# Routed rows of 130 numbers, added in DRAM one unit at a time

**Trace summary.** How to read it: one execution, slowest core, us unless ns; L and a number is a source line. 1 busy time by engine, 2 the same in 40 slices (tenths; PEclk the granted TensorE clock), 3 DMA queues, 4 the chain that set the end, 5 groups by cost and what they waited for, 6 DMA issues and landing times.

```text
span 1135.4 us, 25192 instructions
## 1 busy us (share of the span) xinstructions
PE 898.2 (79%) x7543; PEld 377.6 (33%) x7543; DVE 848.6 (75%) x1266; ACT 747.6 (66%) x1457; POOL 333.4 (29%) x673
## 2 busy tenths in 40 slices
PE   4769989999997997997997999997232297887850
PEld 3422222222332222232232232223232176666640
DVE  6889989998996997997996999883663165565533
ACT  2726878887886886886886888885233265565530
POOL 4441431031030130121121112113577235544550
PEclk9868999999998998998998999998555599999885
DMA  3341242232232222123223214101122466667636
GB/s 103 118 133 55 77 169 76 79 112 77 79 111 72 77 99 91 58 79 109 74 68 123 75 56 138 72 39 57 52 102 104 125 198 219 200 210 220 200 98 222
DMA packets 78374, 125.66 MB, mean 111 GB/s; under 512 B 12868, under 2 KB 47487, under 8 KB 78272
## 3 DMA queue, kind: packets, MB, share of 16 engines
q1 hardware_dynamic: 72256, 111.60, 30.2%
q0 software_dynamic: 6016, 12.64, 3.1%
HBM read 60.17 MB, written 65.46 MB: 111 GB/s over the span
## 4 chain that ended last, share of the span: by engine, by line
PE 47%; issue 12%; DMA 11%; ACT 10%; DVE 9%; POOL 6%; SPq 5%; DVEq 1%; ACTq 0%; POOLq 0%
PE psum L1309 18%; PE psum L1340 18%; ACT probs L779 8%; POOL rows_dram L673 5%; DMA w1u<-w_dram 4%; DVE nmax L987 3%; PE psum L1492 3%; PE psum L1297 2%; DMA q_stack<-nmaxT 2%; DMA y_dram<-y_rows,gu 2%; SPq L345 2%; PE psum L1326 2%; DMA out<-out_sb 1%; POOL y_dram L680 1%; ACT hid_hl L834 1%
## 5 line engine op out<-in xcount | busy, mean ns | idle before, releaser
L987 DVE TENSOR_REDUCE nmax<-psum 128x1 f32<-128x1024 f32 x512 | 594.4, 1217 | 69.9 <-PE psum L1297 67.2
L779 ACT ACTIVATE probs<-psum 128x512 f32<-128x512 f32 x1024 | 556.1, 595 | 115.1 <-PE psum L1309 108.9
L1309 PE MATMUL psum<-q_stack,k_stack 51*128 51x512 bf16 x1024 | 333.0, 390 | 41.6 <-issue 24.4
L1297 PE MATMUL psum<-k_stack,q_stack 48*128 48x512 bf16 x1024 | 333.7, 396 | 13.8 <-DVE nmax L987 11.2
L1340 PE MATMUL psum<-probs,v_stage 128*32 128x256 f32 x4096 | 332.5, 397 | 0.7
L544 POOL CAST nmax_p<-nmax 128x8 bf16<-128x8 f32 x64 | 12.1, 189 | 482.3 <-DVE nmax L987 482.3
L1340 PEld LDWEIGHTS psum<-probs,v_stage 128*32 128x32 f32 x4096 | 81.6, 108 | 205.4 <-ACT probs L779 145.4
L1309 PEld LDWEIGHTS psum<-q_stack,k_stack 51*128 51x128 bf16 x1024 | 68.3, 93 | 243.7 <-ACT probs L779 172.7
L680 POOL DMA_INDIRECT y_dram<-y_rows,gu x92 | 95.7, 1040 | 123.0 <-DVE y_rows L1182 101.1
L1168 DVE TENSOR_TENSOR hid_hl<-hid,hid_hl 128x512 fp32r<-128x512 f32 x92 | 64.3, 699 | 79.8 <-ACT hid_hl L834 78.2
L1492 PE MATMUL psum<-xuT,w1u 128*128 128x512 f32 x276 | 81.3, 451 | 32.8 <-DMA w1u<-w_dram 28.5
(11 more groups left out here) (174 smaller groups left out, 743.1 us busy)
## 6 DMA issues: line engine op xcount, KB each, us to landing
rows_dram<-no_rows SPq DMA_DIRECT2D x65, 514.0 KB, 3.9
w1u<-w_dram SPq DMA_DIRECT2D x23, 514.0 KB, 4.5
w2u<-w_dram SPq DMA_DIRECT2D x23, 512.5 KB, 4.7
gu<-rows_dram SPq DMA_DIRECT2D x23, 258.0 KB
xu<-rows_dram SPq DMA_DIRECT2D x23, 256.0 KB, 3.5
w_dram<-w_parts SPq DMA_DIRECT2D x8, 514.0 KB, 4.5
w_dram<-w_parts SPq DMA_DIRECT2D x8, 512.5 KB, 6.1
w_raw<-in_L_ffn_W SPq DMA_DIRECT2D x16, 256.0 KB, 4.1
```

Of the source, the lines that this page charges most:

```text
L779: nc.scalar.activation(probs[:, kt % RING, half * 512:(half + 1) * 512], st_bank(s, j), ACT.Exp, scale=SCALE).then_inc(exp_done, 1)
L987: nc.vector.tensor_reduce(nmax[:, s, qt:qt + 1], bank(mx_bank((s - AHEAD) % SLOTS, qt), 2), AX.X, ALU.max, negate=True).then_inc(mx_free, 1)
L1297: ins = mm(bank(at + half), q_stack[rows_of(s, 0, ROWS), place(s), qt * P:(qt + 1) * P], k_stack[rows_of(s, 0, ROWS), place(s), half * 512 ...
L1309: mm(st_bank(s, j), k_stack[rows_of(s, 0, KROWS), place(s), kt * P:(kt + 1) * P], q_stack[rows_of(s, 0, KROWS), place(s), half * 512:(half ...
```

**Starting point.**

| what | us |
|---|---|
| median of 3 runs | 1141.02 |
| the profiled execution's own time | 1137.25 |
| its span on the core | 1135.4 |
| PE, DVE, ACT, POOL busy in the span | 898.2, 848.6, 747.6, 333.4 |
| units, 930 to 1090: PE, POOL busy in the 160 us | 133.18, 78.69 |
| units, 930 to 1090: DMA share, GB/s | 0.66, 206 |
| last pass, 1110 to 1136: DMA share, GB/s | 0.66, 242 |

**Task.**

```python
h = _layernorm(x) * (1 + cb) + sb
gates = (einsum('bsd,de->bse', h, gate_w) + gate_b) / temperature
weights, indices = top_k(gates, 2)
weights = softmax(weights)
all_out = gelu(h @ W1[e] + b1[e]) @ W2[e] + b2[e]        # of every expert e
out = sum(take_along_axis(all_out, indices) * weights)   # the two chosen
x = x + gb * out
```

**Patch.** A row holds h, the weight and the address: 130 numbers instead of 257, loaded in one piece. The gate gb moves from ScalarE in routing to the last pass on VectorE. A unit's weights and addresses are copied by GpSimd into small buffers, four deep. The sends add to one row per token in a DRAM table that SyncE clears early in attention; rows that no token owns get addresses of their own behind the tokens, and are sent as well. Because the two rows of a token are added to the same place, a unit's sends wait until those of the unit before have landed. The loops of GpSimd and VectorE over the units are written out.

```diff
-    ROW = 2 * D + 1
+    ROW = D + 2
+    WAYS = 4
...
@@ loads of the units, SyncE
             def load_x(u):
                 if u >= 2:
                     sp.wait_ge(xuT_mm, u - 1)
-                src = rows_dram[ds(row_of(u), BLK), 0:D].rearrange("(p t) d -> p t d", p=P)
-                sp.dma_start(xu[:, u % 2, :, :], src).then_inc(x_in[u % 2], 16)
-
-            def load_gates(u):
-                if u >= 2:
-                    sp.wait_ge(y_scaled, u - 1)
-                    sp.wait_ge(y_sent[u % 2], BT * 16 * (u // 2))
-                src = rows_dram[ds(row_of(u), BLK), D:ROW].rearrange("(p t) d -> p t d", p=P)
-                sp.dma_start(gu[:, u % 2, :, :], src).then_inc(g_in[u % 2], 16)
+                    sp.wait_ge(unit_taken, u - 1)
+                src = rows_dram[ds(row_of(u), BLK), :].rearrange("(p t) d -> p (t d)", p=P)
+                sp.dma_start(xu[:, u % 2, :, :].rearrange("p t d -> p (t d)"), src).then_inc(x_in[u % 2], 16)
...
@@ sends of the units, GpSimd
-            def send(u, q):
-                wait_apart(pool, y_scaled, u + 1)
+            def take(u):
+
+                q = u % 2
+                pool.wait_ge(x_in[q], 16 * (u // 2 + 1))
+                if u >= WAYS:
+                    pool.wait_ge(y_sent[q], BT * 16 * (u // 2 - 1))
+                nc.gpsimd.tensor_copy(unit_w[:, u % WAYS, :], xu[:, q, :, D])
+                nc.gpsimd.tensor_copy(unit_to[:, u % WAYS, :], xu[:, q, :, D + 1].bitcast(U32)).then_inc(unit_taken, 1)
+
+            def send(u):
+
+                q = u % 2
+                pool.wait_ge(unit_taken, u + 1)
+                pool.wait_ge(y_scaled, u + 1)
+                if u:
+                    pool.wait_ge(y_sent[1 - q], BT * 16 * ((u - 1) // 2 + 1))
                 for t in range(BT):
                     nc.gpsimd.indirect_dma_start(
-                        y_dram, bass.IndirectOffsetOnAxis(ap=gu[:, q, t, D:D + 1].bitcast(U32), axis=0),
-                        y_rows[:, q, t, :], None, bounds_check=2 * N - 1, oob_is_err=False).then_inc(y_sent[q], 16)
-
-            with pool.Fori(0, UNITS // 2) as h:
-                for q in range(2):
-                    send(2 * h + q, q)
-            send(UNITS - 1, 0)
+                        y_dram, bass.IndirectOffsetOnAxis(ap=unit_to[:, u % WAYS, t:t + 1], axis=0),
+                        y_rows[:, q, t, :], None, compute_op=ALU.add).then_inc(y_sent[q], 16)
+
+            pool.wait_ge(y_cleared, (N // BLK + 1) * 16)
+            take(0)
+            take(1)
+            for u in range(UNITS):
+                if u + 2 < UNITS:
+                    take(u + 2)
+                send(u)
...
@@ routing, ScalarE: make_gates becomes exp_gap
-                act.wait_ge(wts_ready, g + 1)
-                for n in range(2):
-                    for t in range(GT):
-                        ins = nc.scalar.activation(row_buf[:, r, n, t, D:2 * D], gbB[:, b, :], ACT.Copy,
-                                                   scale=wts[:, k, n, t:t + 1])
-                ins.then_inc(gates_made, 1)
...
@@ last pass, VectorE
+            def gate_up(g):
                 dve.wait_ge(y_loaded[g], 16)
-                nc.vector.tensor_tensor(out_sb[:, q, 0, :], y_in[:, g, 0, :], y_in[:, g, 1, :], ALU.add).then_inc(sum_chain, 1)
...
-                if g >= 2:
-                    dve.wait_ge(out_stored[q], g // 2 * 16)
...
+                nc.vector.tensor_tensor(
+                    y_in[:, g, 1, :].rearrange("p (t d) -> p t d", t=GT), y_in[:, g, 0, :].rearrange("p (t d) -> p t d", t=GT),
+                    gbB[:, g // KG:g // KG + 1, :].broadcast_to([P, GT, D]), ALU.mult).then_inc(gated, 1)
+
+            def residual_up(g):
+                dve.wait_ge(gated, g + 1)
+                nc.vector.tensor_tensor(y_in[:, g, 0, :], y_in[:, g, 1, :], x_sb[:, g, :, :].rearrange("p t d -> p (t d)"),
+                                        ALU.add).then_inc(out_ready, 1)
...
```

More of the change, by code:

```diff
@@ L62, in adaln_block @@
     UNITS = N * 2 // BLK + E - 1
-    ROW = 2 * D + 1
+    ROW = D + 2
+    WAYS = 4
     W1ROW, W2ROW = 2 * F + FC, 2 * F + 1
-    NOWHERE = 1 << 20
     ROW_RING = 4
@@ L144, in adaln_block @@
         gap = sb("gap", [P, KG, 3, GT])
-        wts = sb("wts", [P, KG, 2, GT])
         rank = sb("rank", [P, GT, E])
@@ L193, in adaln_block @@
                 w2u = su("w2u", [P, 2, W2ROW], F32R)
-                xu = su("xu", [P, 2, BT, D])
-                gu = su("gu", [P, 2, BT, D + 1])
+                xu = su("xu", [P, 2, BT, ROW])
+                unit_w = su("unit_w", [P, WAYS, BT])
+                unit_to = su("unit_to", [P, WAYS, BT], U32)
                 xuT = su("xuT", [P, 2, 2, BLK], F32R)
@@ L201, in adaln_block @@
             y_in = sf("y_in", [P, NG, 2, GT * D])
-            out_sb = sf("out_sb", [P, 2, 2, GT * D])
         psum = ctx.enter_context(nc.psum_tensor("psum", [P, 8 * 512], F32))
@@ L241, in adaln_block @@
         w2_dram = nc.dram_tensor("w2_dram", (E, P, W2ROW), F32, kind="Internal").ap()
-        y_dram = nc.dram_tensor("y_dram", (2 * N, D), F32, kind="Internal").ap()
+        y_dram = nc.dram_tensor("y_dram", (N + BLK, D), F32, kind="Internal").ap()
         k_dram = nc.dram_tensor("k_dram", (B * H, DK, NPART, S), BF16, kind="Internal").ap()
@@ L268, in adaln_block @@
             sem(n) for n in ("modB_mm", "modB_copied", "modB_ready", "rows_made", "x2T_ready", "h2_ready", "g_mm"))
-        h2_copied, logit_gap, gap_exp, wts_ready, gates_made, chosen_ready, tally_done, rank_mm, pos_ready = (
-            sem(n) for n in ("h2_copied", "logit_gap", "gap_exp", "wts_ready", "gates_made", "chosen_ready", "tally_done",
+        h2_copied, logit_gap, gap_exp, wts_ready, chosen_ready, tally_done, rank_mm, pos_ready = (
+            sem(n) for n in ("h2_copied", "logit_gap", "gap_exp", "wts_ready", "chosen_ready", "tally_done",
                              "rank_mm", "pos_ready"))
         totals_mm, units_ready, dest_made = sem("totals_mm"), sem("units_ready"), sem("dest_made")
-        no_rows_made, rows_cleared = sem("no_rows_made"), sem("rows_cleared")
+        no_rows_made, rows_cleared, y_cleared = sem("no_rows_made"), sem("rows_cleared"), sem("y_cleared")
         rows_sent = [sem(f"rows_sent{r}") for r in range(ROW_RING)]
         w12_loaded, w_split, w_stored = sem("w12_loaded"), sem("w_split"), sem("w_stored")
-        x_in, g_in, w1_in, w2_in, y_sent = ([sem(f"{n}{q}") for q in range(2)]
-                                            for n in ("x_in", "g_in", "w1_in", "w2_in", "y_sent"))
+        x_in, w1_in, w2_in, y_sent = ([sem(f"{n}{q}") for q in range(2)] for n in ("x_in", "w1_in", "w2_in", "y_sent"))
         xuT_mm, x_high, x_low, up_mm, gelu_done, low_done, down_mm, y_evac, back_mm, y_scaled = (
@@ L280, in adaln_block @@
                              "y_scaled"))
-        high_chain, sum_chain, out_ready = (sem(n) for n in ("high_chain", "sum_chain", "out_ready"))
-        out_stored = [sem(f"out_stored{q}") for q in range(2)]
+        unit_taken, high_chain, gated, out_ready, out_stored = (
+            sem(n) for n in ("unit_taken", "high_chain", "gated", "out_ready", "out_stored"))
         y_loaded = [sem(f"y_loaded{g}") for g in range(NG)]
@@ L392, in attention @@
                             sp.wait_ge(no_rows_made, 1)
+                            for n in range(N // BLK + 1):
+                                sp.dma_start(y_dram[n * BLK:(n + 1) * BLK, :].rearrange("(p t) d -> p t d", p=P),
+                                             no_rows[:, :, 0:D]).then_inc(y_cleared, 16)
                         for n in range(3):
@@ L463, in _ @@
             for step in range(-4, UNITS):
-                for load, u in ((load_x, step + 4), (load_w1, step + 3), (load_w2, step + 2), (load_gates, step + 1)):
+                for load, u in ((load_x, step + 4), (load_w1, step + 3), (load_w2, step + 2)):
                     if 0 <= u < UNITS:
@@ L469, in _ @@
                 sp.wait_ge(y_sent[q], BT * 16 * ((UNITS + 1 - q) // 2))
-            y_v = y_dram.rearrange("(k g p t) d -> g p k (t d)", k=2, p=P, t=GT)
+            y_v = y_dram[0:N, :].rearrange("(g p t) d -> g p (t d)", p=P, t=GT)
             for g in range(NG):
-                sp.dma_start(y_in[:, g, :, :], y_v[g]).then_inc(y_loaded[g], 16)
+                sp.dma_start(y_in[:, g, 0, :], y_v[g]).then_inc(y_loaded[g], 16)
             for g in range(NG):
                 sp.wait_ge(out_ready, g + 1)
-                sp.dma_start(out_v[g].rearrange("p t d -> p (t d)"), out_sb[:, g % 2, 1, :]).then_inc(out_stored[g % 2], 16)
-            for q in range(2):
-                sp.wait_ge(out_stored[q], NG // 2 * 16)
+                sp.dma_start(out_v[g].rearrange("p t d -> p (t d)"), y_in[:, g, 0, :]).then_inc(out_stored, 16)
+            sp.wait_ge(out_stored, NG * 16)
         @block.gpsimd
@@ L568, in gate_rows @@
                     link(nc.gpsimd.memset(no_rows[:, :, :], 0.0))
```

(67 more changed lines are left out.)

**Predicted.** It took GpSimd's sends, each unit's waiting for the landing of the unit before, to bound the unit stage. 1141 us + 19 for the units - 14 given back = 1146 us, with 1122 to 1175 expected eight times in ten.

**After the run.** New time over old: 1.0607, so slower.

The kernel became slower: 1209.95 us, median of 4 runs, against 1140.47 us before; ratio 1.0607, 95% interval 1.0568 to 1.0645. The span of the profiled execution grew from 1135.4 to 1207.4 us, by 72.0 us.

The account below looks back on a forecast made before the run.

Parts of the forecast that it names:

- Before, the queue of loads holds the units, by a wait for landed sends: Unit stage before: loads of weights and addresses wait for sends of two units earlier to land, holding later loads; not TensorE.
- The change removes that wait: SyncE's load queue in the unit stage: the wait for landed sends goes, with half of each row's bytes and the gate load.
- Sends one unit at a time are the new limit, at 8.9 us a unit: Unit stage: GpSimd's four sends wait for the previous unit's landing; 8.9 us against 8.07, so about 19 us more.
- A send takes 0.98 us, and reading and adding cost 0.2 us a unit: GpSimd's sends: 0.98 us each, 0.30 between; adding, padded rows and less traffic together +0.2 us on 8.7 a unit.
- Routing gives back 5 us: Routing: ScalarE's eight gate rows per group, 2.44 us two or three times on the chain, and a shorter first load save 5 us.
- The last pass gives back 8 to 9 us: Last pass: half the loading and no two-buffer wait, part of the chain's 10.51 us, save 8 to 9 us.
- The other side: with quick landings near 1121 us: Unit stage: landings in 2.3 us, free adding, 7.8 us a unit, ending near 1121 us; faster by over 0.2% had chance 0.36.

**Why the prediction was wrong.**

It forecast 1146 us with a range of 1122 to 1175; the kernel took 1209.95. The direction was right, but partly by luck: the forecast's reason, sends that follow one another unit by unit, is not what set the pace, and the loss was more than ten times what was forecast.

The main cause of the outcome is a round of waits that carried three units before the change and carries two after it. GpSimd copies a unit's weights and addresses out of the x buffer, this copy stands in its program behind the four sends of the unit before, and SyncE's load of x waits for it, with the w1 load behind it in the same queue. Two units then share a round of 24.8 us, where in the chain of before three shared one of 25.8. SyncE waited 165.5 us for these copies, TensorE 83.1 us for w1. With the copy alone moved ahead of those sends the kernel took 1168.84 us, 41 of the 69.5 us lost. The second cause is the price of adding: with sends that overwrite and nothing else changed it took 1176.52 us, 33 us less. The two work on the same round and don't simply add: with the copy moved and sends that overwrite it took 1114.05 us, 96 us less than the changed kernel and 25 less than before, which took 1138.63 us beside it. (Sends that overwrite leave out the sum of a token's two experts, so these runs price the adding and are no replacement.)

Point by point:

- *Before, the queue of loads holds the units, by a wait for landed sends.* Right: SyncE waited 70.4 us for landings in the units, and the chain of waits ran through them.
- *The change removes that wait.* This step failed. The gate load that waited is gone, but the diff puts a new wait into the x load, the first load of the same queue, and its releaser stands behind the sends in GpSimd's program. The queue stayed coupled to the sends, and more tightly: 165.5 us of waits instead of 70.4, and two units a round instead of three. The prediction read the new wait of the sends in the diff and passed over the new wait of the load.
- *Sends one unit at a time are the new limit, at 8.9 us a unit.* Not in the kernel as it stands: with odd units added into a second table, so that no unit waits for the one just before, it took 1209.53 us, the same; the last units came 9.3 us quicker, and longer rounds and a later start took that back. It became the limit once the copy was moved: 9.9 us a unit, and 40 us less (1128.89 us) when that wait was then taken away.
- *A send takes 0.98 us, and reading and adding cost 0.2 us a unit.* Mis-sized. An adding send holds GpSimd for 1.56 us and lands 3.4 us after its start in the median, where plain sends in the same place take 0.96 and 2.4. At the end of the stage, where nothing but sends is left, a unit takes 9.6 us, about 0.7 of start, three pitches of 1.86 and a landing of 3.3; with plain sends it takes 6.8 there, so adding costs 2.8 us a unit and not 0.2. The prediction's 8.9 missed that by only 0.7, since it had 8.7 for plain sends: it counted the landing from the end of the send and not from its start (1 us), and took before's landing of 3.2. That excess hid most of the missing price of adding. The padded rows show no price: with them plain sends still take 0.96 us each, where before they took 0.98.
- *Routing gives back 5 us.* 2.3 us came in the profiled runs, where the first w1 load that the chain passes starts at 893.25 instead of 895.57, but in the five other runs with the new routing it starts between 891.78 and 897.71, so no gain is shown. GpSimd's sends at their pitch, not ScalarE's gate rows, fill that stage: from the first of the 64 sends to the start of the last it is 81.8 us before and 81.7 after.
- *The last pass gives back 8 to 9 us.* Nearly right: 10.9 us came. VectorE now works through it without a wait for a buffer, as the chain of after shows (start us, us, what):

```profile
1192.39 2.64 DMA y_in<-y_dram
...
1195.05 0.69 DVE y_in L1209
...
1203.67 0.60 DVE y_in L1215
```

- *The other side: with quick landings near 1121 us.* Not reached: the landings took 3.4 us and adding was not free. The nearest adding kernel, with the copy earlier and odd units added into a second table, took 1128.89 us, and it leaves out of the output what the odd units add.

**What to carry to other kernels.**

When a change removes a wait from an in-order queue of loads, look in the same diff for the wait that takes its place, and follow it to the program of the engine that releases it: what stands ahead of the releasing instruction there is now part of the wait. Write the round down with unit numbers: its length divided by the units it carries is the pace, and a buffer freed one instruction group too late takes a unit out of it. A wait that costs nothing on balance can be worth 40 us after another is mended, so test it again.

**What the runs showed of the hardware.**

Adding changed how the sends run, not only how they land. The rows of the queue that carries GpSimd's sends (kind, packets, MB, share of 16 engines' time) over the units, of the changed kernel from 905 to 1195 us:

```profile
q0 software_dynamic: 13248, 6.04, 22.7%
```

and with sends that overwrite, from 905 to 1160 us:

```profile
q0 software_dynamic: 2944, 6.04, 6.6%
```

For 92 sends of 128 rows that is 144 packets a send against 32, for the same bytes. In time of the engines it is 22.7% of 290 us, 66 us, against 6.6% of 255 us, 17 us: about four times as much. GpSimd's time went up from 0.96 to 1.56 us a send and the landing from 2.4 to 3.4 us in the median. The landing of plain sends was not the same in every kernel: with the copy earlier they too landed in 3.4 us in the median.

The Trainium skill, in DMA: Bandwidth & Descriptors, section "Two DMAs through the same engine are not ordered", advises that the issuing engine wait on the first DMA's semaphore before it issues a dependent one. That is the wait that the change puts between units. No run here left it out where two units add to the same row, so nothing here shows what would be lost without it; its price in this kernel was nothing on balance as the change stands and 40 us once the copy was moved.
